# Values product of the second pass in three products of rounded parts, and an unread gelu ahead of ScalarE's wait for the turned rows

**Profiler page.** One profiled execution on the slowest core, in us unless ns is written; L12 is line 12 of the kernel. 1 busy time (PEld: TensorE's weight loads), 2 busy tenths in 40 slices (PEclk: granted clock), 3 DMA queues, 4 the chain that ended last, 5 costly groups with the idle time before them and its releaser, 6 DMA issues. The chain is left out here.

```text
span 2733.5 us, 49596 instructions
## 1 busy us (share of the span) xinstructions
PE 2556.5 (94%) x18484; PEld 1597.0 (58%) x18484; DVE 2095.2 (77%) x3086; ACT 1703.6 (62%) x3167; POOL 561.7 (21%) x1208
## 2 busy tenths in 40 slices
PE   3998899999999999999999999779999999999999
PEld 2885333343344333434443343369999998888888
DVE  7667999999999999999999997054555567777774
ACT  4442577777777777777777777634443444555444
POOL 1110121122111211121211121143334221111111
PEclk7897799999999999999999999989999999999999
DMA  6693330333033303330332030320111000000000
GB/s 135 236 308 132 56 60 11 64 60 60 10 64 60 60 11 64 60 58 13 64 60 54 17 65 31 119 106 34 47 37 42 16 1 17 23 16 17 16 16 24
DMA packets 116444, 160.39 MB, mean 59 GB/s; under 512 B 42155, under 2 KB 75694, under 8 KB 110062
## 3 DMA queue, kind: packets, MB, share of 16 engines
q1 hardware_dynamic: 102750, 152.73, 22.7%
q10 hardware_dynamic: 13456, 4.50, 0.8%
HBM read 94.14 MB, written 61.34 MB: 57 GB/s over the span
## 5 line engine op out<-in xcount | busy, mean ns | idle before, releaser
L1001 ACT ACTIVATE prob<-p_score 128x512 f32<-128x512 f32 x2176 | 1132.6, 606 | 365.6 <-PE p_score L1025 365.2
L953 DVE TENSOR_REDUCE part_max<-p_peak 128x2 f32<-128x1024 f32 x896 | 1060.7, 1215 | 81.0 <-PE p_peak L1058 74.7
L1025 PE MATMUL p_score<-q_op,k_op 50*128 50x512 f32 (+3 forms) x2560 | 868.3, 417 | 58.9 <-DVE part_max L953 16.6
L1058 PE MATMUL p_peak<-k_op,q_op 48*128 48x512 f32 (+3 forms) x2560 | 873.7, 437 | 13.0 <-DVE part_max L953 10.3
L1025 PEld LDWEIGHTS p_score<-q_op,k_op 50*128 50x128 f32 x2560 | 405.8, 186 | 582.9 <-DVE part_max L953 322.1
L1081 PE MATMUL p_out<-prob,v_op 128*32 128x512 f32 (+3 forms) x5120 | 587.3, 540 | 0.0
L1058 PEld LDWEIGHTS p_peak<-k_op,q_op 48*128 48x128 f32 x2560 | 402.4, 190 | 28.8 <-DVE part_max L953 24.1
L1592 PE MATMUL d_y<-down_half,d_hidden 128*128 128x256 f32 x3072 | 381.9, 284 | 2.6 <-DVE d_hidden L1368 2.6
L1580 PE MATMUL d_h<-d_x_t,up_half 128*128 128x512 f32 x1536 | 370.2, 398 | 11.7 <-DVE d_x_t L1363 5.9
L1592 PEld LDWEIGHTS d_y<-down_half,d_hidden 128*128 128x128 f32 x3072 | 371.0, 190 | 4.0 <-DVE d_hidden L1368 3.1
L1580 PEld LDWEIGHTS d_h<-d_x_t,up_half 128*128 128x128 f32 x1536 | 285.6, 188 | 84.8 <-ACT d_gelu L1487 12.3
(11 more groups left out here) (125 smaller groups left out, 2202.6 us busy)
## 6 DMA issues: line engine op xcount, KB each, us to landing
q_op<-q_parts SPq DMA_DIRECT2D x96, 256.0 KB, 7.5
k_op<-k_parts SPq DMA_DIRECT2D x96, 256.0 KB, 7.6
q_parts<-a_parts SPq DMA_DIRECT2D x32, 512.0 KB, 3.8
k_parts<-a_parts SPq DMA_DIRECT2D x32, 512.0 KB, 5.6
ctx<-o_t SPq DMA_DIRECT2D x64, 256.0 KB, 2.5
x_early<-in_L_attn_a_x SPq DMA_DIRECT2D x16, 512.0 KB, 6.4
num<-ctx SPq DMA_DIRECT2D x64, 128.0 KB
inv_rows<-inv SPq DMA_DIRECT2D x64, 128.0 KB
```

The costliest lines, as they stand in the source:

```text
L953: dve.tensor_reduce(part_max[:, g, 2 * p:2 * p + 2, at], tile, AX.X, ALU.max)\
L1001: act.activation(prob[:, i % ST.PBUF, par, :], p_s[:, ST.place(z, s, par)], ACT.Exp, scale=SCALE)\
L1025: return pe.matmul(out[:, at:at + n], k_op[z][half(par, ROWS), p, kb * P:(kb + 1) * P], q_op[z][half(par, ROWS), p, q0:q0 + n], start=True ...
L1058: return pe.matmul(bank[:, at:at + n], q_op[y][half(par, PROD), p, q0:q0 + P], k_op[y][half(par, PROD), p, key:key + n], start=start, stop ...
```

**Starting point.**

| what | value |
|---|---|
| time, median of 3 runs | 2734.65 us (2733.38 to 2737.73) |
| the profiled execution's own time | 2735.26 us |
| its span | 2733.5 us |
| PE busy over the span | 2556.5 us (94%) |
| PE weight load busy | 1597.0 us (58%) |
| DVE (VectorE) busy | 2095.2 us (77%) |
| ACT (ScalarE) busy | 1703.6 us (62%) |
| POOL (GpSimd) busy | 561.7 us (21%) |
| PE busy in the 34 us from 2440 us | 33.62 us, granted clock 1.00 |
| DVE and ACT busy in the same 34 us | 23.30 us and 15.38 us |

**Computes.**

```python
def _L0_attn_b_ref(x, time_decay, time_mix_k, time_mix_v, time_mix_r, Wk, Wv, Wr, Wo):
    d = jnp.exp(-jnp.exp(time_decay))
    ...
    prev = jnp.swapaxes(prev, 0, 1)          # decaying sum of the rows before
    v_in = x * time_mix_v + prev * (1.0 - time_mix_v)
    r_in = x * time_mix_r + prev * (1.0 - time_mix_r)
    v = jnp.einsum('bsh,oh->bso', v_in, Wv)
    r = jax.nn.sigmoid(jnp.einsum('bsh,oh->bso', r_in, Wr))
    out = r * jnp.einsum('bsh,oh->bso', v, Wo)
    return out
...
x = x + _L0_attn_b_ref(_layernorm(x, axis=-1), ...)
x = x + _L0_ffn_ref(_layernorm(x, axis=-1), ...)   # einsum, butterfly, gelu, butterfly, einsum
```

**Modification.** The values product of the second pass is made of three products of rounded parts: ScalarE copies `v_in` to a float32r tile `v_high` ahead of the last gelu of the body, VectorE subtracts it from `v_in` into `v_low` ahead of the low part of the last hidden tile, and TensorE waits for that. `w_vo` is split likewise once, at the start of the last body of the first pass. The parts lie in tiles that the first pass used. And ScalarE takes a gelu of one column, whose output nothing reads, ahead of its wait for the turned mixer rows.

```diff
--- before.py
+++ after.py
@@ -1146,7 +1146,10 @@
 
         mix_t = num[:, 0]
         r_in = num[:, 1]
-        v_in = inv
+        v_in = inv[:]
+        v_high = a_t
+        v_low = a_low
+        vo_high = wo_half[0]
         state = sb("state", [P, CT, 1 + BLK])
         mix_rows = sb("mix_rows", [P, TT, D])
         diff = sb("diff", [P, CT, BLK])
@@ -1157,6 +1160,7 @@
         x_t = [sb(f"x_t{i}", [P, CT, BLK], F32R) for i in range(2)]
         hidden = [sb(f"hidden{i}", [P, HT, BLK], F32R) for i in range(2)]
         gelu = sb("gelu", [P, RAW, BLK])
+        spare = sb("spare", [P, NBLK])
         stats = sb("stats", [P, 2, TT, 6])
         mean_var = sb("mean_var", [P, 2, TT, 2])
         var_eps = sb("var_eps", [P, 2, TT])
@@ -1200,6 +1204,10 @@
         summed = sem("summed")
         diffed = sem("diffed")
         mixed = sem("mixed")
+        v_split = sem("v_split")
+        v_rest = sem("v_rest")
+        vo_split = sem("vo_split")
+        vo_rest = sem("vo_rest")
         stored = [sem(f"stored{i}") for i in range(2)]
         block = ctx.enter_context(nc.Block())
         tiles = "b (n j p) c -> (b n) p j c"
@@ -1343,6 +1351,14 @@
                                                        state[:, c, 0:BLK], ALU.mult, ALU.add)
                     ins.then_inc(mixed, 1)
 
+            def low_half_of_values(b, j):
+                wait(dve, v_split, b * BPS + j + 1)
+                dve.tensor_tensor(v_low[:], v_in, v_high[:], ALU.subtract).then_inc(v_rest, 1)
+
+            def low_half_of_vo():
+                wait(dve, vo_split, 1)
+                dve.tensor_tensor(k.vo_low[:], k.w_vo[:], vo_high[:], ALU.subtract).then_inc(vo_rest, 1)
+
             def low_half_of_matrices():
                 for i, (_, raw, high, low) in enumerate(k.pieces):
                     wait(dve, weights_high, i + 1)
@@ -1429,9 +1445,13 @@
             def body(first, b, j):
                 after = following(first, b, j)
                 later = after and following(*after)
+                if (first, b, j) == (True, *LAST):
+                    low_half_of_vo()
                 for m in range(HT):
                     if after and not after[0] and m < 4:
                         decay_sum(*after[1:], m)
+                    if after and not after[0] and m == HT - 1:
+                        low_half_of_values(*after[1:])
                     low_half_of_hidden(first, b, j, m)
                     if after and after[0] and m == 2:
                         low_half_of_context(*after[1:])
@@ -1477,10 +1497,27 @@
                         ins = act.activation(gate[:, 2 * a:2 * a + 2], p_w[:, 2 * a:2 * a + 2], ACT.Sigmoid)
                     ins.then_inc(gate_done, 1)
 
+            def high_half_of_values(b, j):
+                wait(act, mixed, 2 * (b * BPS + j) + 2)
+                act.activation(v_high[:], v_in, ACT.Copy).then_inc(v_split, 1)
+
+            def high_half_of_vo():
+                wait(act, w_ready, NBLK)
+                act.activation(vo_high[:], k.w_vo[:], ACT.Copy).then_inc(vo_split, 1)
+
+            def gelu_table(first, b, j):
+
+                if not first:
+                    t = b * BPS + j
+                    act.activation(spare[:, t:t + 1], k.hidden_bias[:, 0:1], ACT.Gelu)
+
             def gelus(first, b, j, lo, hi):
 
                 t = along(first, b, j)
+                after = following(first, b, j)
                 for m in range(lo, hi + (hi == HT)):
+                    if after and not after[0] and m == HT - 1:
+                        high_half_of_values(*after[1:])
                     if m < HT:
                         wait(act, h_ready, HT * t + m + 1)
                         wait(act, h_low, HT * t + m + 1 - RAW)
@@ -1503,7 +1540,10 @@
 
             def body(first, b, j):
                 after = following(first, b, j)
+                if (first, b, j) == (True, *LAST):
+                    high_half_of_vo()
                 if after:
+                    gelu_table(*after)
                     copy_a(*after)
                 gelus(first, b, j, 0, HT)
                 if after:
@@ -1542,6 +1582,14 @@
                                         start=(c == 0), stop=(c == CT - 1))
                 return ins
 
+            def parts_product(out, left, right):
+                for a in range(TT):
+                    for c in range(CT):
+                        for l, r in HALVES:
+                            ins = pe.matmul(out[:, a], left[l][:, c, a * P:(a + 1) * P], right[r][:, c],
+                                            start=(c == 0 and l + r == 0), stop=(c == CT - 1 and l == 1))
+                return ins
+
             def gate_product(first, b, j):
                 if not first:
                     t = b * BPS + j
@@ -1556,17 +1604,13 @@
                     wait(pe, w_read, t)
                     if t == 0:
                         wait(pe, wo_low, 1)
-                    for a in range(TT):
-                        for c in range(CT):
-                            for l, r in HALVES:
-                                ins = pe.matmul(p_w[:, a], (a_t, a_low)[l][:, c, a * P:(a + 1) * P],
-                                                wo_half[r][:, c], start=(c == 0 and l + r == 0),
-                                                stop=(c == CT - 1 and l == 1))
-                    ins.then_inc(w_ready, 1)
+                    parts_product(p_w, (a_t, a_low), wo_half).then_inc(w_ready, 1)
                 else:
                     wait(pe, low_b, CT * t)
-                    wait(pe, mixed, 2 * (b * BPS + j) + 2)
-                    rows_product(p_mix, v_in, k.w_vo).then_inc(w_ready, 1)
+                    wait(pe, v_rest, b * BPS + j + 1)
+                    if (b, j) == (0, 0):
+                        wait(pe, vo_rest, 1)
+                    parts_product(p_mix, (v_high, v_low), (vo_high, k.vo_low)).then_inc(w_ready, 1)
 
             def up(first, b, j):
                 t = along(first, b, j)
@@ -1620,7 +1664,8 @@
 
 def memory_map(nc):
     m = Map()
-    m.values = nc.sbuf_base
+    m.square = -(-nc.sbuf_base // 32) * 32
+    m.values = m.square + 2 * 1024
     m.operands = m.values + 64 * 1024
     m.attention_early = m.operands + 32 * 1024 + 12 * 1024
     m.late = m.operands + 32 * 1024
@@ -1635,6 +1680,8 @@
 def shared_tensors(nc, k, w):
 
 
+    k.w_vo = Shelf(nc, k.map.square, k.map.values)("w_vo", [P, CT, D])
+    k.vo_low = Shelf(nc, k.map.square, k.map.values)("vo_low", [P, CT, D], F32R)
     k.v_all = Shelf(nc, k.map.values, k.map.operands)("v_all", [P, UNITS, KB, GH * HD])
     k.x_all = Shelf(nc, k.map.values, k.map.operands)("x_all", [P, NBLK, TT, D])
     even = Shelf(nc, k.map.operands, k.map.late)
@@ -1783,7 +1830,6 @@
         k.hidden_bias = sb("hidden_bias", [P, HT])
         k.channel = sb("channel", [P, 5, CT])
         k.w_r = sb("w_r", [P, CT, D])
-        k.w_vo = sb("w_vo", [P, CT, D])
         k.setup_done = sem("setup_done")
         k.map = memory_map(nc)
         shared_tensors(nc, k, w)
```

**Forecast.** TensorE was taken to bound the second pass; the new 0.95 us wait outweighed the savings, making each body 0.25 us longer. Fifteen such bodies cost 4 us, the one without statistics gives back 0.7 us: 2737.5 us, range 2730 to 2744.

**Outcome.** About level: a run takes 0.23% less time than it did.

The changed kernel takes 2729.39 us (median of 12 runs, 2726.65 to 2731.39) against 2735.2 us of the kernel before (12 runs, 2733.23 to 2738.55): ratio 0.9977, 95% interval 0.9968 to 0.9986. The profiled execution took 2730.11 us, with a span of 2728.4 us.

A forecast was written before the change was run, and what follows sets the result against it.

The forecast's parts named there:

- The second pass is set by TensorE, and the table load delays the first gelu of a body.: Second pass: TensorE sets the time, standing still only because gelu's table load begins after the copy of the turned rows.
- That stop is 0.38 us a body.: TensorE's wait for the first gelu: 0.38 us, 15 times, 5.8 us together, which the unread gelu would win back.
- The product of parts saves 0.3 to 0.5 us: Values product: 24 matmuls of down's kind, 2.95 us together, take its place: 0.3 to 0.5 us less.
- VectorE's low part comes late, and TensorE waits 0.95 us for it.: Before the values product: TensorE could start at about 2464.95, its gate product done at 2463.99, a new wait of 0.95 us.
- the rival that the prediction named: VectorE reaches the subtraction 0.5 us sooner, the new wait halves, each body gains 0.25 us: 2730 us; no own chance given.
- The body without statistics gives back 0.7 us: Second pass: fifteen longer bodies cost 4 us, and the one body without statistics gives back 0.7 us.
- The copy on ScalarE, which the prediction took to be free: ScalarE's copy of the values delays the last gelu by about 1 us, which down doesn't feel.
- The sum.: Each second-pass body: savings of 0.7 to 0.9 us against the new wait of 0.95 us, the body 0.25 us longer.
- With no wait at all: Case in which TensorE does not wait for VectorE's low part before the values product: 2722 us; no own chance given.

**Why the prediction was wrong.**

The prediction forecast no change, with a slight loss: 2737.5 us, 2.3 to 3 us over the kernel before. The measured time is 5.8 us below the kernel before, outside the stated range of 2730 to 2744 us.

The main cause of the outcome: two gains, 0.63 us a body from the early table load and 0.60 us from the product of parts, outweigh one new wait that costs 0.91 us, and 0.32 us a body, 15 times, are left. Each number is seen by itself. With the unread gelu alone the kernel took 2724.13 us beside 2734.41 us before. With the product of parts and its split moved ahead, ScalarE's copy by one tile and VectorE's subtraction by two, and without the gelu, it took 2725.31 us; there TensorE has no wait before the product. With the gelu and the early split together it took 2716.97 us, and the sum of the two single gains (10.3 + 9.1 = 19.4 us) is near its 17.4 us. The wait's cost is the stretch from the gate product to the turning for the next `up`: 15.74 us in the changed kernel against 14.83 us with the split moved ahead. The changed kernel as it stands is 12.4 us slower than the one with the split moved ahead (2729.39 against 2716.97 us, of two sessions; the kernel before differed by 0.8 us between them).

Point by point:

- *The second pass is set by TensorE, and the table load delays the first gelu of a body.* Right. With the gelu alone, `up` ran without a stop.
- *That stop is 0.38 us a body.* Wrong by size, and the first term that failed. The profile's idle time counts from the modelled end of the last matmul to the next start. The distance between starts counts what was lost: the first 12 matmuls of `up` took 2452.43 - 2449.01 = 3.42 us to the next start, while the 36 behind them took 8.49 / 36 = 0.236 us each, so 12 take 2.83 us. The loss was 0.59 us, and 0.63 us by the whole of `up` (11.91 against 11.28 us). The trace had it all before the change. The Trainium skill, "Perfetto Trace Analysis", section "Tensor Engine Instruction (MATMUL, LD_WEIGHTS)", says that a matmul's reported end is estimated from its size and a delay and not observed; this trace agrees, as 12 matmuls were shown 3.04 us long that hold TensorE for 2.83 us.
- *The product of parts saves 0.3 to 0.5 us*, and the sum used the low end, 2467.64 - 2464.37 = 3.27 us against 2.95 us. Wrong by size, the second term that failed. The product in float32 held TensorE for 3.45 us, as the gate product of the same shape does up to the start of what comes next. At 3.27 us the first matmul of `down` seems to be shown ahead of its place, for the 72 matmuls then took 8.71 us to the next group, and in the changed kernel the same 72 take 2443.78 - 2435.26 = 8.52 us, 0.118 us each. So 24 such matmuls take 2.84 us, and 3.45 - 2.84 = 0.61 us is saved; the run without the wait shows 0.60 us.
- *VectorE's low part comes late, and TensorE waits 0.95 us for it.* Right in mechanism, and near in size in part by luck: the product started 4.28 - 3.45 = 0.83 us later behind the gate product, and the whole stretch lost 0.91 us. Both sides of the wait were read too late. The low part ended 15.4 us behind the start of `up` where 15.8 to 16.0 us was forecast. VectorE reached the two low halves ahead of it after 2461.30 - 2448.28 = 13.02 us instead of 13.52 us: 0.23 us because the hidden tiles came sooner, and 0.27 us in the statistics, in which a pause of 0.16 us was gone. The gate product was done at 14.73 us where 14.98 us was forecast, since the gelu gave more. So the rival that the prediction named (VectorE half a microsecond sooner, the wait halved, 2730 us) had its condition nearly met, but the wait did not halve, as TensorE too was sooner. That the time came out near that rival's comes from the two terms above.
- *The body without statistics gives back 0.7 us* (the last one with a values product). Only in part: it took 31.30 us against 31.52 us for the others, 0.2 us. In it VectorE waited for ScalarE's rounding copy for 1.35 us, because ScalarE's copy of the values stands ahead of it, and the values product again started 2684.28 - 2680.23 = 4.05 us behind the gate product. The copy on ScalarE, which the prediction took to be free, thus is felt there; and with the gelu away it delays VectorE in the other bodies too, if only by 0.2 us (the two low halves ahead of the subtraction spread over 1.44 us against 1.26 us).
- *The sum.* With the predicted terms, -0.38 - 0.32 + 0.95 = +0.25 us a body. With the measured ones, -0.63 - 0.60 + 0.91 = -0.32 us. The wait, the only term that took a chain of steps to work out, came out near; the two that looked like plain reading of rows gave the wrong sign. With no wait at all the prediction put the time at 2722 us, and the kernel with the split moved ahead took 2716.97 us: the same two terms, too small.

That the time fell by 5.8 us, which is also the total idle time shown in the kernel before for the stop in `up`, is chance: removing that stop alone was worth 10.3 us.

**What to carry to other kernels.**

Measure what a stop of TensorE costs, and what a group of matmuls takes, by the distance from start to start, over a stretch that is bounded by groups of the same kind on either side; the idle column showed 0.38 us of a 0.63 us loss. When a term of the sum is a difference of two readings of half a microsecond, check each against a second pair of rows, as the sign hangs on it.

When a product gets a new operand made by another engine, its place in that engine's program order is part of the change: moving two instructions of 1.05 and 1.22 us by one and two tiles turned a gain of 5.8 us into one of 17.4 us. A gain upstream of such a wait is partly lost in a longer wait: the gelu is worth 10.3 us alone, and it moved the time by 6 to 7 us where the late split stood behind it (2735.65 us without it, 2729.39 us with it).

**What the runs showed of the hardware.**

The last `down` of the kernel comes behind a stop of 2.62 us, alike in all six traces (the kernels before and after, the gelu alone, the parts alone, the parts split earlier with and without the gelu). Its 96 matmuls took 13.14 us in the trace before, 11.63 us in the one after, 14.38 us in the one with the split earlier and the gelu, and 13.14 to 13.15 us in the other three. The granted clock differs with them. Stretches of 4 us behind the stop, the kernel before, the changed one, and the one with the split earlier (stretch, length, busy us of PE, PEld, DVE, ACT and POOL, granted clock, DMA share, GB/s):

```profile
2717.00:2721.00 4.00, 3.95 (x20) 3.95 (x21) 0.00 (x0) 0.00 (x0) 0.00 (x0) 0.57 0.00 0
```

```profile
2717.00:2721.00 4.00, 4.00 (x36) 4.00 (x36) 0.69 (x1) 0.00 (x0) 0.00 (x0) 1.00 0.00 0
```

```profile
2698.00:2702.00 4.00, 3.72 (x17) 3.72 (x18) 0.22 (x1) 0.00 (x0) 0.00 (x0) 0.50 0.00 0
```

At 1.00 TensorE starts 36 matmuls in 4 us and at 0.57 it starts 20; 0.50 is the lower of its two levels, 1.2 GHz in place of 2.4 GHz. After the same stop the clock fell in five traces and not in the one of the changed kernel, so a single trace carries up to 2.8 us that no edit explains (there is one trace of each kernel, and what decides it stays open), and 1.5 us of the 5.1 us between the two profiled spans is of this kind. And the first `up` of the first pass, ahead of all that differs in the bodies compared here, began anywhere from 1785.16 to 1790.60 us in the six traces. For changes of a few microseconds the spans of two traces can't be compared; bodies in the middle of a pass can, and they repeat to 0.03 us.

ScalarE's table load took 1.28 us, and the gelu behind it began at once, as in the body before the one shown, in the kernel before:

```profile
2417.42 1.09 ACT L1460 ACTIVATE num<-d_w 128x512 f32<-128x512 f32 x2 [2.62 <-PE d_w L1524]
2418.53 1.28 ACT L1487 ACT_TABLE_LOAD   x1
2419.82 1.27 ACT L1487 ACTIVATE d_gelu<-d_h,hidden_bias 128x512 f32<-128x512 f32 x2
```

The copy ahead ended at 2418.51 and the gelu began at 2419.82, so the switch cost 1.3 us. The Trainium skill, "ScalarE: Activation LUTs", section "What ACT_TABLE_LOAD costs", gives 1283 ns for the load, which this trace agrees with, and some 2.66 us with a drain, which is not seen here; the measurement decides.
